# Paged attention in groups of four key heads, with one transpose for the new keys of a group and another order of the load queue

### What is the reference?

```python
q, k = rope(rmsnorm(x @ Wq.T)), rope(rmsnorm(x @ Wk.T)); v = x @ Wv.T
k_all = concat([k_cache[block_table], k]); v_all = concat([v_cache[block_table], v])
scores = einsum('bqhd,bkhd->bhqk', q, k_all) * SCALE          # 512 cached + 32 new keys
scores = where(valid, scores, -1e30)
o = einsum('bhqk,bkhd->bqhd', softmax(scores), v_all)
x = x + o @ Wo.T
# then a gated MLP with LoRA, a LoRA layer, a labeler layer
```

### What does the change do?

The layout of the keys becomes the new keys first, then the 16 pages, once instead of at both ends, so a split takes 544 columns and not 576. `norm`'s 32 new-key columns are copied by ACT to a tile that holds those of four units (`copy_new`); PE transposes that tile once per four units (`transpose_new`), and ACT copies it to SBUF once per four units. The new values are laid out in four row blocks to match. `mix` runs four units behind `transposes` instead of one, into quarters of one PSUM bank per group, and DVE copies the bank out once per four units, 128x512 instead of four times 128x128, seven units behind. One mask tile is used instead of two. SP queues the keys of sequence b first, then the new values of b-1, then the stores of b-3, in two halves. POOL issues the gather of values at step 7 of a sequence instead of 3.

```diff
-        "k": [sb(f"k_pages{n}", [P, NPP + 2, HK, PSIZE]) for n in range(2)],
+        "k": [sb(f"k_pages{n}", [P, NPP + 1, HK, PSIZE]) for n in range(2)],
...
-    for slot in (0, NPP + 1):
-        sp.dma_start(kv["k"][n][:, slot, :, :].rearrange("d h k -> d (h k)"),
-                     s["k"][bass.ds(b, 1), :, :].rearrange("o d x -> d (o x)")).then_inc(kv["k_in"][n], 16)
+    sp.dma_start(kv["k"][n][:, 0, :, :].rearrange("d h k -> d (h k)"),
+                 s["k"][bass.ds(b, 1), :, :].rearrange("o d x -> d (o x)")).then_inc(kv["k_in"][n], 16)
...
         sb = lambda name, shape, dt=F32: ctx.enter_context(nc.sbuf_tensor(name, shape, dt))
+        GROUP = 4
         PROBS = 4
+        MIX_LAG = 4
...
         vn, pn = kv["vn"], kv["pn"]
-        mask = [sb(f"mask{n}", [P, KEYS]) for n in range(2)]
+        mask = sb("mask", [P, KEYS])
         RING = 4
-        k_hi = [sb(f"k_hi{n}", [P, NPP + 2, PSIZE], F32R) for n in range(RING)]
-        k_lo = [sb(f"k_lo{n}", [P, NPP + 2, PSIZE], F32R) for n in range(RING)]
+        k_hi = [sb(f"k_hi{n}", [P, NPP + 1, PSIZE], F32R) for n in range(RING)]
+        k_lo = [sb(f"k_lo{n}", [P, NPP + 1, PSIZE], F32R) for n in range(RING)]
...
         pr = [sb(f"probs{n}", [P, KEYS]) for n in range(PROBS)]
+        pnew = [sb(f"probs_new{n}", [P, GROUP, SEQ]) for n in range(2)]
         tot = [sb(f"total{n}", [P, 1]) for n in range(2)]
         inv = [sb(f"inv{n}", [P, 1]) for n in range(2)]
-        pt = [sb(f"probs_t{n}", [P, KCH, P]) for n in range(2)]
-        o = [sb(f"o_t{n}", [P, HK, P]) for n in range(2)]
+        pt = [sb(f"probs_t{n}", [P, KCH, P]) for n in range(MIX_LAG)]
+        o = [sb(f"o_t{n}", [P, GROUP, P]) for n in range(2)]
...
         vn_in = [sem(f"v_new_in{n}") for n in range(2)]
...
-        K_DMAS = KLOAD + 3
+        pnew_done, pn_done, pn_out = sem("pnew_done"), sem("pn_done"), sem("pn_out")
+        K_DMAS = KLOAD + 2
...
         AHEAD = 3
-        OUT_LAG = 4
+        GROUPS = UNITS // GROUP
+        HALVES = HK // GROUP
+        OUT_LAG = MIX_LAG + 3
...
             return two.rearrange("p (g x) -> p g x", g=2)[:, :, 0:WIDE]
-        CHUNK = [c // CPH * (WIDE + KHALF) + c % CPH * P for c in range(KCH)]
-        NEW = WIDE - KHALF
+        def mix_bank(g, r=None):
+            at = (6 + g % 2) * BANK
+            return ps[:, at:at + BANK] if r is None else ps[:, at + r * P:at + r * P + P]
+        CHUNK = [c // CPH * WIDE + KHALF + c % CPH * P for c in range(KCH)]
...
             def _(sp):
-                def store(it, n):
-                    sp.wait_ge(o_done, (it * 2 + n + 1) * HK)
-                    sp.dma_start(s["o"][:, :, bass.ds((it * 2 + n) * P, P)].rearrange("k d x -> d k x"),
-                                 o[n][:, :, :]).then_inc(o_st[n], 16)
+                def store(b, half):
+                    sp.wait_ge(o_done, b * HALVES + half + 1)
+                    sp.dma_start(s["o"][half * GROUP:half * GROUP + GROUP, :, bass.ds(b * P, P)].rearrange("k d x -> d k x"),
+                                 o[half][:, :, :]).then_inc(o_st[half], 16)
+                def load_v_new(b, n):
+                    by_head = lambda v: v.rearrange("s (g r d) -> s g r d", g=HALVES, r=GROUP)
+                    for r in range(GROUP):
+                        sp.dma_start(by_head(vn[n][r * SEQ:r * SEQ + SEQ, :])[:, :, r, :],
+                                     by_head(s["v"][bass.ds(b * SEQ, SEQ), :])[:, :, r, :]).then_inc(vn_in[n], 16)
                 for n in range(4):
                     sp.wait_ge(kv["v_out"][n], TILES // 2 * 16)
-                def body(it, first, last):
+                def keys(b, n):
+                    if not isinstance(b, int) or b >= 2:
+                        sp.wait_ge(k_lo_done, (b - 1) * HK)
+                        sp.wait_ge(q_lo_done, (b - 1) * HK)
+                    load_new(sp, s, kv, b, n)
+                    for j in range(KLOAD):
+                        load_page(sp, a, t, kv, b, n, j)
+                def behind(b, n):
+                    if not isinstance(b, int) or b >= 3:
+                        sp.wait_ge(pv_done, (b - 2) * HK)
+                    load_v_new(b - 1, 1 - n)
+                    if not isinstance(b, int) or b >= 3:
+                        for half in range(HALVES):
+                            store(b - 3, half)
+                def body(it):
                     for n in range(2):
-                        b = it * 2 + n
-                        if not first:
-                            sp.wait_ge(k_lo_done, (b - 1) * HK)
-                            sp.wait_ge(q_lo_done, (b - 1) * HK)
-                        if not first or n == 1:
-                            load_new(sp, s, kv, b, n)
-                            for j in range(KLOAD):
-                                load_page(sp, a, t, kv, b, n, j)
-                        if not first:
-                            sp.wait_ge(pv_done, (b - 1) * HK)
-                        sp.dma_start(vn[n][0:SEQ, :], s["v"][bass.ds(b * SEQ, SEQ), :]).then_inc(vn_in[n], 16)
-                        if not first:
-                            store(it - 1, n)
-                    if last:
-                        for n in range(2):
-                            load_out_w(sp, a, wo, n, n)
-                            sp.wait_ge(o_st[n], PAIRS // 2 * 16)
-                        for n in range(2):
-                            load_out_o(sp, s, wo, n, n, 0)
-                pairs(sp, body, last=True)
+                        keys(it * 2 + n, n)
+                        behind(it * 2 + n, n)
+                keys(1, 1)
+                behind(1, 1)
+                body(1)
+                with sp.Fori(2, PAIRS) as it:
+                    body(it)
+                behind(BATCH, 0)
                 for n in range(2):
-                    store(PAIRS - 1, n)
+                    load_out_w(sp, a, wo, n, n)
+                    sp.wait_ge(o_st[n], BATCH // 2 * 16)
+                for n in range(2):
+                    load_out_o(sp, s, wo, n, n, 0)
+                for b in range(BATCH - 2, BATCH):
+                    for half in range(HALVES):
+                        store(b, half)
...
             def _(pool):
...
-                        if at == OUT_LAG - 1:
+                        if at == HK - 1:
...
                             if n == 0 and not first:
...
-                        half = lambda k: k[slot][:, 1 - g:NPP + 2 - g, g * KHALF:g * KHALF + KHALF]
+                        half = lambda k: k[slot][:, :, g * KHALF:g * KHALF + KHALF]
...
                     for c in range(KCH):
-                        nc.tensor.transpose(ps[:, (4 + b) * BANK + c * P:(4 + b) * BANK + c * P + P],
-                                            src[:, CHUNK[c]:CHUNK[c] + P], ident)
-                    wait(pe, o_done, u - 1)
-                    nc.tensor.transpose(ps[0:SEQ, (6 + b) * BANK:(6 + b) * BANK + P], src[:, NEW:NEW + SEQ], ident)\
-                      .then_inc(pt_done, 1)
+                        last = nc.tensor.transpose(ps[:, (4 + b) * BANK + c * P:(4 + b) * BANK + c * P + P],
+                                                   src[:, CHUNK[c]:CHUNK[c] + P], ident)
+                    last.then_inc(pt_done, 1)
+                def transpose_new(it, j):
+                    g = j // GROUP
+                    pe.wait_ge(pnew_done, it * UNITS + j + 1)
+                    wait(pe, o_done, it * GROUPS + g - 1)
+                    nc.tensor.transpose(mix_bank(g, 0), pnew[g % 2][:, :, :].rearrange("p r k -> p (r k)"), ident)\
+                      .then_inc(pn_done, 1)
                 def mix(it, j):
-                    u, n, h, b = it * UNITS + j, j // HK, j % HK, j % 2
+                    u, n, h = it * UNITS + j, j // HK, j % HK
+                    g, r = j // GROUP, j % GROUP
                     if h == 0:
                         pe.wait_ge(v_in[n], (it + 1) * 16 * KCH)
-                        pe.wait_ge(vn_in[n], (it + 1) * 16)
+                        pe.wait_ge(vn_in[n], (it + 1) * 16 * GROUP)
+                    if r == 0:
+                        pe.wait_ge(pn_out, it * GROUPS + g + 1)
                     pe.wait_ge(pt_out, u + 1)
-                    dst = ps[:, (6 + b) * BANK + P:(6 + b) * BANK + 2 * P]
+                    dst, cols = mix_bank(g, r), slice(h * D, h * D + D)
                     for c in range(KCH):
-                        nc.tensor.matmul(dst, vg[n][:, c, h * D:h * D + D], pt[b][:, c, :], start=(c == 0), stop=False)
-                    nc.tensor.matmul(dst, vn[n][:, h * D:h * D + D], pn[b][:, :], start=False, stop=True)\
-                      .then_inc(pv_done, 1)
+                        nc.tensor.matmul(dst, vg[n][:, c, cols], pt[r][:, c, :], start=(c == 0), stop=False)
+                    nc.tensor.matmul(dst, vn[n][:, cols], pn[g % 2][:, :], start=False, stop=True).then_inc(pv_done, 1)
...
                 def body(it, first, last):
...
-                        if j >= 1:
```

(66 more changed lines are left out.)

### What did one profiled run look like?

One profiled execution on the slowest core, in us unless ns is written; L12 is line 12 of the kernel. 1 busy time (PEld: TensorE's weight loads), 2 busy tenths in 40 slices (PEclk: granted clock), 3 DMA queues, 4 the chain that ended last, 5 costly groups with the idle time before them and its releaser, 6 DMA issues. The chain is left out here.

```text
span 1511.7 us, 31471 instructions
## 1 busy us (share of the span) xinstructions
PE 1448.6 (96%) x9132; PEld 1294.0 (86%) x9132; DVE 1026.9 (68%) x2333; ACT 910.1 (60%) x2158; POOL 723.2 (48%) x1009
## 2 busy tenths in 40 slices
PE   5999999989999999999999999989999999999998
PEld 4778888879999999999999999978888788778886
DVE  8989999538999999889998898853322332243223
ACT  5878888647888888788877787743320332123221
POOL 7556565556777877777777777510000022000100
PEclk9999999999999999999999999999999999999999
DMA  5224243487888888988888888765220433432211
GB/s 162 85 84 166 85 154 124 144 303 247 271 274 281 274 277 289 295 260 274 276 265 266 274 284 257 289 248 217 117 83 0 168 112 117 137 105 73 95 56 49
DMA packets 191454, 284.80 MB, mean 188 GB/s; under 512 B 15650, under 2 KB 151074, under 8 KB 185379
## 3 DMA queue, kind: packets, MB, share of 16 engines
q1 hardware_dynamic: 163490, 184.15, 37.5%
q0 software_dynamic: 27904, 99.90, 19.3%
HBM read 239.95 MB, written 44.04 MB: 188 GB/s over the span
## 5 line engine op out<-in xcount | busy, mean ns | idle before, releaser
L841 PE MATMUL ps<-probs_t,v_pages 128*128 128x128 f32 x2048 | 274.5, 278 | 9.3 <-ACT probs_new_t L878 7.2
L841 PEld LDWEIGHTS ps<-probs_t,v_pages 128*128 128x128 f32 x2048 | 251.7, 194 | 14.2 <-ACT probs_new_t L878 8.3
L892 ACT ACTIVATE probs<-probs,low 128x544 f32<-128x544 f32 x256 | 192.0, 750 | 111.3 <-DVE low L936 110.3
L929 DVE TENSOR_TENSOR k_lo<-k_pages,k_hi 128x576 fp32r<-128x576 f32 x256 | 198.2, 775 | 49.2 <-ACT k_hi L869 49.2
L114 PE MATMUL ps<-k_hi,q_lo 128*128 128x272 f32 x512 | 172.0, 336 | 15.6 <-DVE k_lo L929 8.0
L936 DVE CUSTOM_DVE_ANT_0 probs<-ps,mask 128x544 f32<-128x544 f32 x256 | 182.7, 714 | 0.0
L869 ACT ACTIVATE k_hi<-k_pages 128x576 fp32r<-128x576 f32 x256 | 170.6, 668 | 12.9 <-DMA k_pages<-in_k_pages 12.1
L923 DVE TENSOR_SCALAR probs<-probs,inv 128x544 f32<-128x544 f32 x256 | 149.3, 583 | 38.3 <-PE ps L116 4.6
L114 PE MATMUL ps<-w_qkv_hi,x_lo 128*128 128x512 f32 x384 | 159.6, 416 | 11.6 <-POOL w_qkv_lo L597 10.3
L215 POOL DMA_INDIRECT v_pages<-in_v_rows,v_rows_now x128 | 131.1, 1024 | 58.5 <-issue 30.4
L202 POOL DMA_INDIRECT k_pages<-in_k_pages,k_rows_now x128 | 131.0, 1024 | 55.1 <-issue 29.3
(11 more groups left out here) (135 smaller groups left out, 3235.6 us busy)
## 6 DMA issues: line engine op xcount, KB each, us to landing
k_pages<-in_k_pages SPq DMA_DIRECT2D x384, 128.0 KB
q_scratch<-k_pages SPq DMA_DIRECT2D x8, 2048.0 KB, 7.3
q<-q_scratch SPq DMA_DIRECT2D x32, 512.0 KB
o_scratch<-o_t SPq DMA_DIRECT2D x32, 512.0 KB
o_in<-o_scratch SPq DMA_DIRECT2D x16, 1024.0 KB, 8.8
w_qkv<-in_w_qkv SPq DMA_DIRECT2D x11, 1024.0 KB, 8.9
w_gu<-in_w_gu SPq DMA_DIRECT2D x22, 512.0 KB, 4.0
k_pages<-k_scratch SPq DMA_DIRECT2D x64, 128.0 KB
```

The source lines that it names most:

```text
L841: nc.tensor.matmul(dst, vg[n][:, c, h * D:h * D + D], pt[b][:, c, :], start=(c == 0), stop=False)
L892: nc.scalar.activation(p[:, :], p[:, :], ACT.Exp, bias=low[b][:, 0:1], scale=-1.0, accum_out=tot[b][:, :]).then_inc(exp_done, 1)
L929: nc.vector.tensor_tensor(k_lo[j % RING][:, :, :], kg[n][:, :, h, :], k_hi[j % RING][:, :, :], ALU.subtract)\
```

### How fast was the old version?

| what | value |
|---|---|
| median of three executions | 1506.84 us (1504.74 to 1507.27) |
| the profiled execution: its own time, its span | 1513.58 us, 1511.7 us |
| busy in the span: PE, PEld, DVE, ACT, POOL | 96%, 86%, 68%, 60%, 48% |
| exponentials of attention, first to last start | 331.1 us to 987.2 us |
| 400 to 600 us: PE, PEld, DVE, ACT, POOL busy | 197.32, 193.98, 186.82, 163.79, 158.57 us |
| 400 to 600 us: DMA share | 0.89 |
| 400 to 1050 us: ACT idle before its exponential, until DVE's `lowest` | 99.3 us, 222 times |
| 400 to 1050 us: ACT idle before `split_k`, until a load of keys | 7.8 us, 3 times |

### Faster or slower?

The edit cost 22.6% of the run time.

The changed kernel takes 1848.85 us (median of four, 1846.88 to 1852.59) against 1505.79 us of the kernel before on the same chip: a ratio of 1.2263, interval 1.2232 to 1.2294. The forecast was 1515 us with a range of 1490 to 1530 us.

The account below looks back on a forecast made before the run. A serial loop of VectorE and ScalarE (lowest, exponential, inverse, norm), 20.1 us for eight units, was taken as the bound. The terms 22 - 8 + 3 - 9 = 8 us more gave 1515 us, range 1490 to 1530 us.

Parts of the forecast that it names:

- The order of the queue gives back some time: SP's load queue: keys loaded first, with 7.8 us of waits before, and TensorE's rarer delays of VectorE may give back 9 us.
- VectorE and ScalarE pace attention, not TensorE: Attention: the serial VectorE-ScalarE loop takes 20.1 us for eight units, TensorE 19.4 us, so TensorE is not the bound on average.
- The 19 us that TensorE was spared: TensorE's transposes in attention: about 0.075 us less per unit, 19 us in all, mostly off the path.
- strongest way to the other side: TensorE paces most stretches of attention: 19 us saved less 3 us drain, near 1491 us; chance of faster by over 0.2%: 0.32.
- The copy of 512 columns costs 0.35 us in one unit of four, and the others gain 0.04 us: VectorE's copy out: inverse 0.35 us later 64 times, 22 us more; the other units gain 0.04 us 192 times, 8 us.
- The small copies on ScalarE are free, and the drain costs 3 us: ScalarE's extra small copies fall into its 0.45 us wait for lowest; three more mixes drained at the end cost about 3 us.

### Why was the prediction wrong?

It forecast 1515 us, and the kernel took 1848.85 us. The main cause is that VectorE, before it copies a group out, waits for a store that frees the output tile: 301.6 us in all. The prediction had no term for it. Going through its steps:

- **The order of the queue gives back some time.** This is the step that failed. The prediction counted "the key load that comes first" among the things that may give back 9 us. It treated the queue only as a source of waits for keys, and had no term, and no reason for leaving it out, for the store that the same queue now issues last, nor for the output tile that this store must free. The change put a store behind the keys and new values of a later sequence, and at the same time cut the output tiles from two whole sequences to the two halves of one. VectorE's copy out then waited for a store 301.6 us, 29 waits of about 10 us; of 333.6 us between the two spans, that is nine tenths. With the stores moved ahead in the queue and the same two tiles, the kernel took 1561.6 us; with four tiles and the same queue, 1558.1 us. Each alone removes 287 to 291 us. This is the main cause, and it is shown from both sides.
- **Why a store is late.** Behind the pages, the moment of its issue hardly counts. With one store moved ahead of four small loads of new values, and issued 3.1 us sooner after the first load, it freed its tile 22.2 us after the start of the loads against 22.6 us (medians of 29), and the kernel took 1837.6 us. With that store moved ahead of the twelve pages, and the other one ahead of the new values, the waits fell to 3.9 us. So a store waits for data in flight, and the runs do not say for certain which. One candidate is the pages ahead of it in its own queue. The other is the four gathers of values, 2 MB, that GpSimd issues 5 to 9 us before the store since the change moved them from step 3 to step 7. When their issue began the DMA engines were 0.41 busy though pages were being issued too; 4 us later they were full, and stayed so until the store was done, and the sequence with the latest gather also had the latest store. No run moved the gather back in the changed kernel. The Trainium skill, DMA: Bandwidth & Descriptors, section "Queues, rings and completion order", says that on each DMA engine the descriptors of a ring are consumed in the order of the ring. The runs fit that rule, 22.2 against 22.6 us, but do not single it out.
- **VectorE and ScalarE pace attention, not TensorE.** Not settled. The prediction set a serial loop of lowest value, exponential, inverse and scaling, 20.1 us for eight units, above TensorE's 19.4 us. Its 20.1 us held lengthened scalings (0.77 and 0.80 us instead of 0.50 us): one undisturbed unit of that loop took 2.36 us before, less than TensorE's 2.43 us, and 2.36 us after, against TensorE's 2.32 us. The 19 us that TensorE was spared did not come through, but neither were the two engines independent: with four output tiles ScalarE waited 85.5 us for TensorE's multiplication with the values (14.1 us for TensorE before). The prediction's strongest way to the other side, 1491 us with TensorE as the pace, is not what happened in any run.
- **The copy of 512 columns costs 0.35 us in one unit of four, and the others gain 0.04 us.** Measured: the inverse comes 0.24 us later in that unit (1.24 us after the lowest value against 1.00 us), and the others gain nothing, as VectorE there waits 0.27 us for the exponential. So 64 large copies come to an estimated 15 us (64 x 0.24 us), where the prediction had 22 us less 8 us, 14 us. Two whole stretches of eight units, 20.25 us with four output tiles against 20.10 us before, differ by less, about 5 us in all, but both hold other small delays. A run that was to test the term directly, with four output tiles and the copy in four quarters, took 1589.5 us, but it had brought in 84.2 us of waits for the group's last multiplication with the values, so the term rests on the traces alone, and that the sum comes near the forecast is luck: the cost was set too high and the gain too, and the two misses cancel.
- **The small copies on ScalarE are free, and the drain costs 3 us.** The rest of the span outside the exponentials grew by 1.2 us. No run tested the first part. The small copies themselves left ScalarE 0.36 us of idle time before the exponential (at 707.84, with four output tiles) of 0.45 us before, but ScalarE's copy of the transposed probabilities, which the prediction did not look at, gained a wait, as the last step says.
- **What nobody had counted: 51 us without the stall.** With four tiles the kernel was still 51 us slower than before. GpSimd waited 29.3 us for keys that it does not use, since queries and keys shared a semaphore, and then issued the gathers of keys and values with two splits of queries between them, so that scores waited for queries. With four tiles and a semaphore for the queries alone the kernel took 1538.3 us; 20 of the 51 us are thus shown. The other 30 us are not settled: 5 to 15 are the large copy, ScalarE still waits 22.3 us for keys (12.1 us before), and the load queue is nearly full. That the queue's new length, with four loads of new values taking 3.0 us where one took 0.3 us, is what delays the keys was only argued. The later gather of values was tried alone in the kernel before and took 1756.8 us, but there the values came too late for a multiplication with the values that runs one unit behind; in the changed kernel it runs four behind and waits 3.7 us for them. So it says that the two must move together, not what the gather costs the splits.
- **A wait that the longer lag built in.** This link is read from the code and the traces and tested by no run, and it may hold part of the open 30 us. There are four tiles for the transposed probabilities. With the multiplication by the values four units behind, ScalarE's copy into a tile waits for the multiplication that TensorE does right behind the transposes, 85.5 us in 82 waits with four output tiles and 44.8 us in 68 with the semaphore as well, where before it waited 14.1 us for the transposes alone. In one such place it waited 3.33 us, and VectorE then 2.16 us for the exponential.

### What carries over to other kernels?

When a change moves a store back in a queue or shrinks the tile that it empties, write down for each buffer who must free it, when it is next written, and what data is in flight before the store, in its own queue and in the others; both dates have to be in the sum before any engine's busy time is. Date a store by when that data has landed, not by its issue. When a consumer is moved further behind, count the tiles between: a ring as long as the lag makes the writer wait for the reader of the same step. And a wait that several engines seem to share is one wait: follow it to the row that names something not itself waiting, here a copy that used to be the cheapest thing on its engine.

### What did the runs show of the hardware?

- With the DMA engines full (share 0.94 to 1.07 from 698 to 706 us, up to 405 GB/s), a store of 256 KB issued right behind twelve loads of 128 KB freed its tile after 6.6 us, and one issued 3.1 us later, behind four more loads of 32 KB, after 4.1 us (medians of 29): nearly the same moment counted from the start of the loads.
- A pause of 10 us costs TensorE more than the pause. After it the first multiplication of a unit with the values took 1.92 us at a granted clock of 0.51 (709.3 to 711.8), and the next 1.06 us at 1.00. In stretches of 200 us with a pause in each sequence the granted clock of attention was 0.81 to 0.84, against 0.98 to 1.00 before; its two levels are 1.2 and 2.4 GHz. The slow multiplication reached VectorE: ScalarE's copy behind it waited 1.21 us (712.01), and VectorE 1.12 us for the exponential (713.48), where it waits 0.27 us in other units. With four output tiles a pause of 2.2 us was followed by the same slow multiplication, 1.91 us. The rows, of TensorE in the changed kernel:

```profile
709.70 1.92 PE L876 MATMUL ps<-probs_t,v_pages 128*128 128x128 f32 x8
...
713.00 1.06 PE L876 MATMUL ps<-probs_t,v_pages 128*128 128x128 f32 x8
```

- The Trainium skill, TensorE: Matmul & The Clock Gate, section "Part 1: The HAM clock gate", calls the throttled state the default, which activity releases. By that rule, the trace agrees: a granted clock of 0.50 at the end of the pause and 1.92 us behind it, 1.00 and 1.06 us one unit later.
- VectorE's copy from PSUM took 0.28 us for 128 columns and 0.69 us for 512, so four units' output in one copy costs 0.69 us of VectorE instead of 1.12 us (4 x 0.28 us). The saving of busy time is worth nothing in a unit where VectorE waits for ScalarE anyway.
